# Attention block with two layer norms on eight cores: weight blocks of 512 columns in waves for Wo and W

### What is the reference?

```python
# attention, causal; x: (4, 2048, 4096)
q, k, v = heads(x @ Wq), heads(x @ Wkv), ...
w = softmax(q @ k.T / sqrt(128) + causal)
x = layernorm(x + (w @ v) @ Wo + bo)
# linear layer with a LoRA of 8 adapters of rank 16
h = x @ lora_A.T                       # 128 latent values a token
x = layernorm(x + x @ W.T + bias + (coef * h) @ lora_B)
```

### What was edited?

- Weight blocks of the wide part have 512 columns, one PSUM bank; only the first 512 columns of Wo are still two blocks of 256. Weights stand in DRAM in blocks of [8 k, 512 columns].
- The ring has four units of 8 KB a partition (`UNIT`), each loaded by two DMAs with one semaphore. A unit holds 8 k of 512 columns.
- Order: in a block all tiles multiply with unit 0, then all with unit 1, and so on ("waves"), so all tiles of the pass hold a bank. The first block of the kernel is by tile as before. In the last block of each matrix the first unit is a wave, and then each tile does its remaining 24 products in four pieces of six; in phase 0 one quarter of the tile two before is turned after each piece. The last two tiles are turned in the first wave of W, and the LoRA latents follow the first and the second wave.
- The last two blocks of the last pass are no longer interleaved by tile.
- VectorE: `ahead` for all tiles of a block before its first add, but tile by tile in the first block; three of the four quarters, the fourth is ScalarE's with a semaphore `a_n`.
- SP: residual chunks 0 and 1 of the first rows and both biases are issued before the wait for the last PV. On odd cores the bias buffers lie where keys and values of early groups were. One row more is loaded early, as the ring is shorter by the two LoRA blocks.
- Banks 4 and 5 wait for the last copy of Q that used each.

```diff
@@ -19,7 +19,8 @@
 H = 32
 NPAIR = 16
 FW = 256
-NB = D // FW
+NC = 8
+UNIT = 8192
...
-        self.off_row = self.off_ring + 2 * SLOT
+        self.off_row = self.off_ring + 4 * UNIT
...
+            self.off_bias, misc = (misc, misc + 2048), misc + 4096
+            self.bias_free = 14 * nt
+            assert misc <= self.off_kv + 7 * self.kvg
...
             self.off_hb, after = after, after + self.tok * 2
-            self.off_bias = (after, after + 2048)
-            assert after + 4096 <= OFF_SMALL
+            self.off_bias, after = (after, after + 2048), after + 4096
+            self.bias_free = self.steps
+        self.off_lat, misc = misc, misc + 8192
+        self.off_eye, misc = misc, misc + 256
+        self.off_lora, after = (after, after + 1024), after + 2048
+        assert misc <= self.off_xm and after <= OFF_SMALL
...
+        self.blocks = []
+                cols = [(c * 512, 512) for c in range(NC)]
+                if q == 0 and ph == 0:
+                    cols[0:1] = [(0, FW), (FW, FW)]
+                self.blocks += [(q, ph, c0, w) for c0, w in cols]
...
+        self.units = []
+        self.unit_at = {}
+        self.unit_done = []
+        read = 0
+        for k, (q, ph, c0, w) in enumerate(self.blocks):
+            n = UNIT // (2 * w)
+            for kc in range(0, DC, n) if k else ():
+                self.unit_at[k, kc] = len(self.units)
+                self.units.append((k, kc, n))
+                if kc + n == DC and ph == 0:
+                    self.unit_done.append(("t_g", self.job_at[k, passes[q][-1]] + 1))
+                else:
+                    read += 1
+                    self.unit_done.append(("t_w", read))
+
         self.seq = []
-        for q, tiles in enumerate(passes):
-            groups = self.lora_groups(q)
-            held = []
-            for n, (jq, ph, b, i) in enumerate(self.jobs):
-                if jq != q:
-                    continue
-                k = tiles.index(i)
-                if ph == 1 and b == 0:
-                    if k == 0:
-                        self.seq.append(("lora", q, 0))
-                    if k == 3:
-                        self.seq.append(("lora", q, 1))
-                    self.seq.append(("main", n, 0))
-                    held.append(n)
-                    for z in [z for z in held if self.jobs[z][3] in groups[0] or k >= 3]:
-                        self.seq.append(("close", z, 0))
-                        held.remove(z)
-                    if k < 2:
-                        self.seq.append(("turn", q, tiles[len(tiles) - 2 + k]))
-                else:
-                    self.seq.append(("main", n, 0))
-                    self.seq.append(("close", n, 0))
-                    if ph == 0 and b == NB - 1 and k >= 2:
-                        self.seq.append(("turn", q, tiles[k - 2]))
-            assert not held
+        for k, (q, ph, c0, w) in enumerate(self.blocks):
+            tiles = passes[q]
+
+            def main(i, a, b):
+                self.seq.append(("mm", self.job_at[k, i], (a, b)))
+
+            def close(i):
+                self.seq.append(("close", self.job_at[k, i], None))
+
+            def turn(i, j):
+                self.seq.append(("turn", self.y_piece(q, i, j), (i, j)))
+
+            if k == 0:
+                for i in tiles:
+                    main(i, 0, DC)
+                    close(i)
+            elif c0 + w == D:
+                for i in tiles:
+                    main(i, 0, 8)
+                for z, i in enumerate(tiles):
+                    for j in range(4):
+                        main(i, 8 + 6 * j, 14 + 6 * j)
+                        if ph == 0 and z >= 2:
+                            turn(tiles[z - 2], j)
+                    close(i)
+            else:
+                n = UNIT // (2 * w)
+                for kc in range(0, DC, n):
+                    for z, i in enumerate(tiles):
+                        main(i, kc, kc + n)
+                        if ph and c0 == 0 and kc == 0 and z < 4:
+                            turn(tiles[z // 2 - 2], 2 * (z % 2))
+                            turn(tiles[z // 2 - 2], 2 * (z % 2) + 1)
+                        if kc + n == DC:
+                            close(i)
+                    if ph and c0 == 0 and kc < 16:
+                        self.seq.append(("lora", 2 * q + kc // 8, (q, kc // 8)))
...
-                return self.ring[k % 2][:, kc * FW:(kc + 1) * FW]
+                w = self.r.blocks[k][3]
+                n = UNIT // (2 * w)
+                u = self.r.unit_at[k, kc - kc % n]
+                return self.ring[u % 4][:, kc % n * w:(kc % n + 1) * w]
...
+            for u, (k, kc, n) in enumerate(r.units):
+                q, ph, c0, w = r.blocks[k]
+                if u >= 4:
+                    name, count = r.unit_done[u - 4]
+                    g.wait_ge(S[name], count)
+                if k == 1:
+                    src = d_wf[1][:, kc:kc + n, :]
+                else:
+                    src = (d_wt if ph else d_wo)[c0 // 512, kc // 8]
+                dst = m.ring[u % 4].rearrange("p (k w) -> p k w", k=n)
+                for e in range(2):
+                    if u < 2 and 2 * u + e < len(r.ring_early):
+                        g.wait_ge(S["t_s"], r.ring_after[2 * u + e])
+                    if u < 2 and 2 * u + e == len(r.ring_early) or u == 2 and e == 0:
+                        last = r.steps - 1
+                        g.wait_ge(S["tr0%d" % (last % 2)], 16 * r.dma_turns[0, last])
+                        g.wait_ge(S["tr1%d" % (last % 2)], 16 * r.dma_turns[1, last])
+                    h = n // 2
+                    g.dma_start(out=dst[:, e * h:(e + 1) * h, :],
+                                in_=src[:, e * h:(e + 1) * h, :]).then_inc(S["wb%d" % (u % 4)], 16)
+                if ph and kc == 0:
+                    g.dma_start(out=m.lora[c0 // 512 % 2], in_=d_lbt[c0 // 512]).then_inc(S["wl%d" % (c0 // 512 % 2)], 16)
+                if u == 3:
...
-                        t.wait_ge(S["a_q"], len(r.q_tasks))
+                        t.wait_ge(S["a_q"], len(r.q_tasks) - (len(r.q_tasks) - 1 - bk) % 2)
...
+                    if ph == 1 and c0 == 0 and kc % 8 == 0:
+                        t.wait_ge(S["a_y"], r.y_piece(q, i, kc // 8) + 1)
...
+                    if first and k and kc % span == 0:
+                        u = r.unit_at[k, kc]
+                        t.wait_ge(S["wb%d" % (u % 4)], 32 * (u // 4 + 1))
...
+                    elif k and final and kc % span == span - 1:
+                        mm.then_inc(S["t_w"], 1)
...
+                if j < 3:
+                    t.wait_ge(S["v_y"], 3 * (y // 4) + j + 1)
+                else:
+                    t.wait_ge(S["a_n"], y // 4 + 1)
...
+                    i, j = what
+                    sc.wait_ge(S["t_y"], n + 1)
+                    sc.copy(m.y(i, j), bank(r.bank_of["turn", n]).bitcast(BF16)
+                            .rearrange("p (k c) -> p k c", k=8)).then_inc(S["a_y"], 1)
...
+                    sc.wait_ge(S["v_nm"], ln)
                     if ph:
-                        sc.wait_ge(S["v_nm"], ln)
                         sc.activation(m.row[e][:, 2560:4096], m.row[e][:, 2560:4096], AF.Identity,
                                       bias=nmr[:, e:e + 1], scale=rstd[:, e:e + 1]).then_inc(S["a_o"], 1)
+                    else:
+                        sc.activation(m.y(i, 3), m.row[e][:, 3072:4096].rearrange("p (k c) -> p k c", k=8), AF.Identity,
+                                      bias=nmr[:, e:e + 1], scale=rstd[:, e:e + 1]).then_inc(S["a_n"], 1)
...
-                v.wait_ge(S["v_xb"], count["xb"])
+                base[e] = count["xb"]
...
+                v.wait_ge(S["v_xb"], base[e])
                 v.wait_ge(S["t_g"], n + 1)
                 v.tensor_tensor(piece, acc_ps(r, n), piece, ALU.add).then_inc(S["v_r"], 1)
-                if b % 2:
+                if (c0 + w) % 512 == 0:
                     v.wait_ge(S["v_r"], n + 1)
...
-                    for j in range(4):
+                    for j in range(3):
...
+            for k, (q, ph, c0, w) in enumerate(r.blocks):
+                tiles = r.passes[q]
+                if c0 % 512 == 0:
+                    if ph and c0 == 0:
+                        v.wait_ge(S["v_y"], 3 * sum(len(z) for z in r.passes[:q + 1]))
+                        v.wait_ge(S["a_n"], sum(len(z) for z in r.passes[:q + 1]))
+                    for i in tiles if k else ():
+                        ahead(q, ph, c0 // 512, i)
+                if ph and c0 == 0:
+                    lora_out(q, 0)
+                    lora_out(q, 1)
+                for i in tiles:
+                    n = r.job_at[k, i]
+                    if k == 0:
+                        ahead(q, ph, 0, i)
                     added(n)
-                    if r.jobs[n][2] == NB - 1:
+                    if r.ends_rows(n):
...
-            sy.wait_ge(S["t_pv"], r.steps)
```

(12 more changed lines are left out.)

224 lines of the change are left out of this document (84 added, 140 removed).

### What does the profiler show before the change?

One profiled execution on the slowest core, in us unless ns is written; L12 is line 12 of the kernel. 1 busy time (PEld: TensorE's weight loads), 2 busy tenths in 40 slices (PEclk: granted clock), 3 DMA queues, 4 the chain that ended last, 5 costly groups with the idle time before them and its releaser, 6 DMA issues.

```text
span 2110.9 us, 43800 instructions; the slowest of 8 cores (2102.9 to 2110.9 us)
## 1 busy us (share of the span) xinstructions
PE 2008.6 (95%) x16795; PEld 1608.1 (76%) x16795; DVE 801.7 (38%) x2050; ACT 417.8 (20%) x927; POOL 279.9 (13%) x507
## 2 busy tenths in 40 slices
PE   4999999999999999997999989999799998999996
PEld 3988976666666666654888878888688887988885
DVE  0000005555555555554333343334043235333334
ACT  0000005555554555454000020001000002100001
POOL 2213101110101011101111112111011111111110
PEclk8999999999999999998999999999999999999998
DMA  9999939998889988887999849899987866477766
GB/s 152 166 163 166 162 54 127 128 123 125 122 115 122 126 117 123 117 125 115 240 199 199 163 86 150 158 166 168 260 208 161 175 133 119 78 129 134 126 125 220
DMA packets 290308, 308.37 MB, mean 146 GB/s; under 512 B 200496, under 2 KB 204720, under 8 KB 289584
## 3 DMA queue, kind: packets, MB, share of 16 engines
q0 software_dynamic: 81008, 212.99, 62.6%
q1 hardware_dynamic: 209088, 92.48, 22.2%
HBM read 453.18 MB, written 18.87 MB: 224 GB/s over the span
## 4 chain that ended last, share of the span: by engine, by line
PE 85%; DMA 8%; DVE 2%; issue 2%; ACT 1%; SPq 1%; POOL 0%; DVEq 0%; POOLq 0%; ACTq 0%
PE P L630 43%; PE P L533 22%; PE P L499 6%; PE P L502 6%; PE P L588 3%; PE P L558 3%; DMA out<-arena 3%; DMA arena<-arena 2%; DMA arena<-xs 2%; PE P L668 1%; DVE arena L890 1%; DMA arena<-wo 1%; PE P L645 1%; PE P L561 1%; SPq L925 1%
## 5 line engine op out<-in xcount | busy, mean ns | idle before, releaser
L630 PE MATMUL P<-arena 128*128 128x256 bf16 x9216 | 1033.4, 274 | 22.8 <-DVE arena L870 15.7
L630 PEld LDWEIGHTS P<-arena 128*128 128x128 bf16 x9216 | 901.5, 98 | 135.0 <-issue 26.5
L533 PE MATMUL P<-arena 128*128 128x384 bf16 x3072 | 548.9, 326 | 3.1 <-ACT arena L721 2.3
L533 PEld LDWEIGHTS P<-arena 128*128 128x128 bf16 x3072 | 287.1, 98 | 183.3 <-issue 4.8
L870 DVE TENSOR_TENSOR arena<-P,arena 128x256 f32<-128x256 f32 x288 | 121.9, 424 | 569.1 <-PE P L645 292.4
L733 ACT ACTIVATE arena<-arena 128x128 bf16<-128x128 f32 (+8 forms) x288 | 238.6, 828 | 310.9 <-DMA arena<-arena 137.3
L811 DVE TENSOR_SCALAR_CACHE_REDUCE arena<-P 128x128 f32<-128x128 f32 (+7 forms) x256 | 193.7, 757 | 185.4 <-PE P L561 167.4
L499 PE MATMUL P<-arena 128*128 128x256 bf16 (+1 forms) x1280 | 144.7, 268 | 26.8 <-DMA arena<-xs 26.8
L783 ACT ACTIVATE arena<-arena 128x1 f32<-128x1 f32 x18 | 5.3, 295 | 807.2 <-DVE arena L877 807.2
L499 PEld LDWEIGHTS P<-arena 128*128 128x128 bf16 x1280 | 117.7, 100 | 42.0 <-issue 27.6
L502 PE MATMUL P<-arena 128*128 128x256 bf16 x1152 | 142.1, 276 | 0.0
(11 more groups left out here) (48 smaller groups left out, 792.2 us busy)
## 6 DMA issues: line engine op xcount, KB each, us to landing
arena<-wo POOLq DMA_DIRECT2D x128, 512.0 KB, 10.2
arena<-wt POOLq DMA_DIRECT2D x128, 512.0 KB, 9.2
arena<-xs POOLq DMA_DIRECT2D x64, 512.0 KB, 20.8
arena<-wq POOLq DMA_DIRECT2D x128, 256.0 KB, 5.3
arena<-xo SPq DMA_DIRECT2D x72, 256.0 KB, 8.0
out<-arena SPq DMA_DIRECT2D x18, 768.0 KB, 8.0
arena<-arena SPq DMA_TRANSPOSE x288, 4.7
out<-arena SPq DMA_DIRECT2D x9, 512.0 KB, 5.1
```

Of the source, the lines that this page charges most:

```text
L533: mm = t.matmul(out, m.wq[h % NWQ][:, kc * 128:(kc + 1) * 128], m.x_own[:, r.run(c), kc, :], start=(kc == 0), stop=(kc == DC - 1))
L630: mm = t.matmul(out, m.ctx[:, kc, i * 128:(i + 1) * 128], m.wide(k, kc), start=(kc == 0), stop=(kc == DC - 1 and ph == 0))
```

### What were the times without the change?

| what | us |
|---|---|
| median of three runs (lowest, highest) | 2114.06 (2112.6, 2115.67) |
| the profiled execution | 2112.42 |
| its spans, even cores 0, 2, 4, 6 | 2109.3, 2106.1, 2110.9, 2109.4 |
| its spans, odd cores 1, 3, 5, 7 | 2103.5, 2107.2, 2107.6, 2102.9 |
| core 4: TensorE busy | 2008.6 (95%) |
| core 4: VectorE, ScalarE busy | 801.7, 417.8 |

### What was predicted before the run?

Even core 4 was slowest, odd cores 3 to 4 us behind, TensorE's products paced by instruction, not waits. Terms took core 3 from 2107.2 to 2087.1 us, odd cores then slowest; with run offsets 2089 us, range 2082 to 2094.

### Faster or slower?

Change in run time: -1.6%.

The changed kernel takes 2084.02 us (median of four runs, 2082.28 to 2086.41) against 2114.86 of the kernel before in the same comparison (2112.6 to 2124.07): a ratio of 0.9842, 95% interval 0.9828 to 0.9857, so 30.8 us less where 25 were forecast. Some executions of every kernel, before and after the change alike, ran 30 to 240 us longer at a lower granted clock on four or all eight cores; medians and ratios here are of the others. The profiled execution took 2083.79.

The account below looks back on a forecast made before the run.

Parts of the forecast that it names:

- Width: Wide part: one product of 512 columns for two of 256 saves 2.65 ns a pair, 8.9 us odd, 11.9 even.
- Last block: Odd cores' last block of W: waits for late weights go, 8.7 us on core 5, 6.8 on core 3.
- 4 us to spare: Odd cores' last block: the last unit, wanted at +15.5 us, lands 6.2 to 11.4 us after issue.
- Turns: Transposes between Wo and W, spread over the last block: 3.8 us gained on odd cores, 18.7 on even.
- Q banks: Odd cores at the attention's end: waiting for each bank's own Q copy gains 2.1 us, bounds 0 and 2.8.
- Residual and bias loads: Loads moved up on SP before the last PV's end: gain 0, bounds -1 and +1 us; TensorE never waits there.
- Pass change: Even cores between passes: store chain ends some +56 us after the last add, TensorE lasts 39.7; no gain counted.
- Tail: Kernel's end: wider last add +0.3 us, stores at 388 GB/s against 357 seen +1.2, together +1.5 us.
- The first: Rival: on odd cores new waits for copies or late units replace the old ones, 2094 to 2102 us; chance 0.14.
- The second: Rival: even cores set the end through a longer chain of stores at the pass change, 2090 to 2105 us; chance 0.10.
- the fourth: Rival: weights can't keep up in the four-tile pass, even cores lose 42 us, end over 2118 us; chance 0.05.
- The third: Rival: more won than counted, from attention idle, no store backlog, no slower products after waits, 2076 to 2082 us; chance 0.05.

Follow-up runs that it names:

- e1: Changed kernel with each product of 512 columns made as two of 256, order, ring and banks kept: 2094.7 us, ratio 0.99.
- e3: Changed kernel with the last block of W tile by tile, without the wave over its first unit: 2089.99 us, ratio 0.9883.
- e5: Changed kernel with each tile's turns together after a close, all before W begins, not spread between products: 2090.4 us, ratio 0.9882.
- e2: Changed kernel with both Q banks waiting again for the last copy of Q: 2087.9 us, ratio 0.9859.
- e4: Changed kernel with biases and every residual chunk 1 again only after the last PV product: 2086.56 us, ratio 0.9869.
- e9: Changed kernel with biases early, but residual chunk 1 of the early rows behind chunk 0 of the late ones: 2083.4 us, ratio 0.9845.
- e6: Changed kernel with even cores' second-pass weight loads, from the first block's second unit, held until the third row's first store: 2088.1 us, ratio 0.9866.
- e7: Changed kernel with the last block of W in the even cores' first pass as plain waves, loads running on: 2089.63 us, ratio 0.9874.

### Why the prediction came out as it did

**What bounds the kernel.** Right: odd and even cores had to be costed apart, and the odd ones set the end.

**Width.** Right in size: 8.9 us foreseen, 8.9 by e1 (even 11.9 and 12.5). Whether the 2.65 ns a pair are the product's or its weight load's stays open, as both were halved together.

**Last block.** The waits of 8.7 and 6.8 us are gone, and the reason holds, since without the wave 2.9 to 4.0 us of them are back (e3). The "4 us to spare" weren't tested closer than that.

**Turns.** Odd 3.8 foreseen, 4.8 by e5. Even: the waits are down from 17.2 us to 0.8, the one wait of about 1 us included. But e5 brings back only 7.1 of the 18.7 that I had counted, so more than half of that term doesn't hang on spreading the turns; what it hangs on was not tried apart. One candidate is plain in the rows: 14.8 of the 17.2 us stood ahead of the LoRA latent product, which came before all products of W and now comes behind a wave of them, in e5 too. Others are VectorE preparing residuals before the adds and the fourth quarter going to ScalarE.

**Q banks.** The term is too small: 2.8 us by the change and 2.7 by e2, not 2.1. I let VectorE's idle of 2.12 us decide. VectorE does take up part of TensorE's wait (1.3 us on core 7 in e2), but I had left out what follows it: products at a clock of 0.52 on core 7 before, 0.50 in e2. I had seen such slower products behind two other waits and counted them there. That the size agrees with TensorE's own wait of 2.8 us is partly chance.

**Residual and bias loads.** Taken 0, measured 1 to 1.5 us lost (e4, e9), at the edge of the bounds or just past it. "Eight banks cover it" failed: a bank is used up every 1.75 us there, and chunk 1 of the early rows stands in SP's queue ahead of chunk 0 of the late ones.

**Pass change.** This step was wrong: "I count no gain", and one stall of 15 to 20 us. The start was right: 12 us foreseen, and the first store starts 12.0 us ahead of the pass's last product. The price was wrong: I read the chain's stores at their old price, some 20 us each, and even feared for more, though the same change rewrites what lies beside them. From the first store to the last residual it took 44.0 us and not the 67.0 of the kernel before (1464.95 to 1531.92 on core 4), so it ends below the +39.7 us that I had worked out for TensorE.

Part of that is a pause of the loads. In the last block of the pass each tile needs all four units of the ring, so POOL can't load for 16.86 us, and it is in that pause that three of the four tiles close, every 5.4 us, and the first two stores go out, which take 4.9 and 7.3 us. e6 shows the cause by itself: with loads held back, the third store takes 7.2 us and not 17.3. But e7, where the loads run on, still needs only 52.4 us, so the pause is worth, by my estimate, some 8.4 of the 23.0 us. Why the other 14.6 are gone is open; before, POOL issued four loads at a time every 15 us or so, and now two every 7 to 9 us, which no run takes apart. And e7's stall needs both its late start and its slower transfers. So the even cores gained 53.4 and not 33.4 us. Of the 20 us between, 15.7 are this stall and 0.6 the width; the remaining 3.7 I can't place. None of it reached the time, since the odd cores end later.

**Tail.** From the last product to the end of the span: taken +1.5, measured +0.4 on odd cores (10.7 to 11.3 us before, 11.3 to 11.7 after), so no store backlog; the wider add's +0.3 is nearly all. On even cores it is +1.4 in the mean (15.5 and 16.9), which the time doesn't show. The window of core 7 that answers to the earlier trace rows:

```profile
2060.00:2065.00 5.00, 5.00 (x25) 2.25 (x23) 3.79 (x7) 1.96 (x2) 0.00 (x0) 1.00 0.96 388
```

The DMA engines carried just the 388 GB/s that were asked, where I had feared that 357 was their limit.

**The sum.** From the last Q product on, 22.4 us in the mean against 20.1 (core 3) and 22.0 (core 5) by my terms; core by core it is 16.7 and 24.7, so the terms fit the mean and not each core. That the time is 5 us below the point forecast comes mostly from ahead of it: on core 3, which gave the sum of 2087.1, the last Q product ended at 1221.3 in the trace before and at 1210.6 in the one after. The slowest core after is core 7, at 1217.0 + 865.2 = 2082.2.

**Rivals.** The first (new waits for copies and weights) is out: 0.0 us on all wide products of odd cores. The second (even cores last) is out by 27 us, the fourth (weights short in the four-tile pass) by 3.8 us of waits for wo in all. For the fourth I asked a loss of 42 us on even cores; by my own sum, 2077.5 and the 3.1 us between span and median, 37 would have done. Width is not free (e1). The third, more won than counted, holds in parts (no store backlog on odd cores, slower products behind the Q wait gone) but not in its size.

### What carries over to other kernels?

Price a chain of transfers by what will stand beside it after the change, not by its rows before: when the order of the work changes, each queue's pauses move, and a row's second store took 7.3 us in such a pause and 16.6 with the loads going on. When loads are moved up, think through their order again: first the chunk that is wanted first, even if a later one's buffer is free sooner. And where a run's noise comes from a stretch that the change doesn't touch, read the stretches behind it: they settled terms of 1 to 9 us where single executions of one and the same kernel lay 8 us apart. And check what a term's agreement is made of: the Q banks' 2.7 us came out as a sum of a wait, a part of it taken up elsewhere, slower products behind it, and a gain further on.

### What did the runs show of the hardware?

The time from a row's first store to its reload's issue depended on the loads under way, and on the place in the chain. On core 4, for the first, second and third store: 3.0, 5.7 and 7.2 us with no weight loads issued for 29 us (e6); 4.9 and 7.3 in the pause of the changed kernel, and 17.3 for the third, ahead of which three pairs of loads had gone out within 5.4 us; 7.7, 16.6 and 15.4 with a pair every 7 to 9 us (e7). Each is the first store of a row, of the same 512 KB.

At 92 GB/s, 161 or 388, with one weight load for each product, the stream of 512 columns kept 215.8 to 215.9 ns a product at a granted clock of 1.00.

After TensorE had waited 2.8 to 2.9 us for a copy of Q, its granted clock on core 7 was 0.52 (before the change) and 0.50 (e2) in the windows shown above, and 1.00 at the same place where that wait was gone.
